# A graph transformer layer with experts: order of the second pass, of three small weight steps and of the first loads

### What is the reference?

```python
import jax
import jax.numpy as jnp

# x (6250, 256), src and dst (106250 edges, the first 6250 of them count); 4 heads of 64; 8 experts of 1024, top 2
def _layernorm(x, eps=1e-05):
    return (x - x.mean(-1, keepdims=True)) / jnp.sqrt(x.var(-1, keepdims=True) + eps)

def gnn(x, row, col, weight, attn_l, attn_r):
    xt = (x @ weight).reshape(-1, 4, 64)
    alpha_l = jnp.einsum('ehd,hd->eh', xt[row], attn_l)
    alpha_r = jnp.einsum('ehd,hd->eh', xt[col], attn_r)
    alpha = jax.nn.softmax(jax.nn.leaky_relu(alpha_l + alpha_r, 0.01), axis=1)
    tmp = jnp.einsum('nh,nhd->nd', alpha[:n], xt[col[:n]])
    return jnp.broadcast_to(tmp[:, None, :], (n, 4, 64)).reshape(n, 256)

def mix(x, Wqkv, Wproj, bproj, ln_g, ln_b, Wg1, bg1, Wg2, bg2):   # 8 heads of 32
    q, k, v = split(x @ Wqkv)
    k = jax.nn.softmax(k, axis=1)                                  # over all rows
    out = q @ (k^T v)                                              # per head
    xn = layernorm(x) * ln_g + ln_b
    gate = sigmoid(gelu(xn @ Wg1 + bg1) @ Wg2 + bg2)
    return out * gate @ Wproj + bproj

def ffn(xt, Wr, br, ln_g, ln_b, W1, b1, W2, b2):
    logits = xt @ Wr + br
    top_p, top_idx = jax.lax.top_k(softmax(logits), 2)
    weights = top_p / top_p.sum(-1, keepdims=True)
    y[e] = gelu((layernorm(xt) * ln_g[e] + ln_b[e]) @ W1[e] + b1[e]) @ W2[e] + b2[e]
    return sum over the two chosen e of weights * y[e]

xn = _layernorm(x)
x = x + gnn(xn, ...) + mix(xn, ...)
x = x + ffn(_layernorm(x), ...)
```

### What was edited?

- Second pass: `scaled2`, `norms` and the write of the normalised rows follow a table, `SCALED`: four units behind through unit step 8, then catching up to two behind by step 10. Two powers stand ahead of batch 8's gathers and two ahead of batch 9's (before: one and two more). Logits, alphas and mixes of batches 5 to 9 take other steps, and the first of them moves ahead of the pass.
- The value weights' column mean goes from the keys of tile 5 to those of tile 31, its subtraction from step 4 of the maximum to step 18.
- The loads of `attn_c` and `bproj_c` get a semaphore of their own, so the first products wait for three loads and not six. VectorE takes the statistics of tiles 0 to 2 ahead of centring the graph weights, TensorE the product `z` ahead of two sums, and GpSimd the first powers ahead of its wait for eight weight loads.

```diff
--- before.py
+++ after.py
@@ -151,14 +151,14 @@
         BATCHES = [(0, 1), (1, 3), (3, GT)] + [(g * GT, (g + 1) * GT) for g in range(1, NG)]
         batch_of = {t: i for i, (a, b) in enumerate(BATCHES) for t in range(a, b)}
         l_x = sems("l", " ".join(f"x{i}" for i in range(len(BATCHES))))
-        l_w, l_g, l_m, l_f, l_wv, l_b2 = sems("l", "w g m f wv b2")
+        l_w, l_c, l_g, l_m, l_f, l_wv, l_b2 = sems("l", "w c g m f wv b2")
         l_w2 = sems("l", " ".join(f"w2_{e}" for e in range(NE)))
         s_const, s_iota = sems("s", "const iota")
 
         p_dve, p_pe, p_wgc, p_wgts, p_wa, p_wkc, p_wps, p_wptc, p_wpx, p_wq1, p_wq2, p_wq, p_wvc = sems(
             "p", "dve pe wgc wgts wa wkc wps wptc wpx wq1 wq2 wq wvc")
-        DV = {'bc': 2, 'hg': 4, 'same': 5, 'ua': 7, 'wre': 8, 'wac': 10, 'uz': 11, 'wah': 12, 'wal': 13, 'bg1': 14, 'bp': 15, 'half': 16}
-        PEP = {'cm': 1, 'cen': 2, 's2': 3, 'wgt': 4, 'cenh': 5, 'lnb': 6, 'bpw': 7, 'z': 8, 'wk': 9, 'wpt': 10, 'wpe': 11, 'wv': 12}
+        DV = {'lnb': 1, 'hg': 3, 'same': 4, 'wre': 5, 'wac': 7, 'bc': 8, 'ua': 10, 'uz': 11, 'wah': 12, 'wal': 13, 'bg1': 14, 'bp': 15, 'half': 16}
+        PEP = {'cm': 1, 'cen': 2, 's2': 3, 'wgt': 4, 'cenh': 5, 'z': 6, 'lnb': 7, 'bpw': 8, 'wk': 9, 'wpt': 10, 'wpe': 11, 'wv': 12}
         a_xtr, a_xT, a_st, a_mv, a_va, a_rs, a_std, a_tab, a_hg, a_lx, a_mm, a_gelu, a_htr, a_hgT, a_xb, a_ln, a_pad = sems(
             "a", "xtr xT st mv va rs std tab hg lx mm gelu htr hgT xb ln pad")
         a_out = sems("a", "out0 out1")
@@ -199,8 +199,10 @@
         A1B_LOGITS, A1B_ALPHA, A1B_MIX = {24: 0, 38: 1}, {27: 0, 41: 1}, {30: 0, 44: 1}
         A2_LOGITS, A2_ALPHA, A2_MIX = {3: 2, 7: 3, 12: 4}, {3: 2, 7: 3, 12: 4}, {5: 2, 9: 3}
         A2_ADD = {11: 1}
-        BEFORE_GATHER = {8: 1, 9: 3}
-        B_LOGITS, B_ALPHA, B_MIX = {0: 5, 1: 6, 3: 7, 4: 8, 6: 9}, {1: 5, 2: 6, 4: 7, 5: 8, 7: 9}, {1: 5, 2: 6, 4: 7, 5: 8, 7: 9}
+        BEFORE_GATHER = {8: 2, 9: 4}
+        B_LOGITS, B_ALPHA, B_MIX = {0: 6, 3: 7, 4: 8, 7: 9}, {1: 6, 4: 7, 5: 8, 8: 9}, {0: 5, 1: 6, 4: 7, 5: 8, 8: 9}
+
+        SCALED = [0, 0, 0, 0, 1, 2, 3, 4, 5, 7, 9, 10, 11, 12, 13, 14]
 
         @block.sync
         def _(sp):
@@ -252,10 +254,10 @@
                     sp.wait_ge(g_addl, NB)
                     for t, a in ((br_sb, br), (flng_sb, flng), (flnb_sb, flnb), (b1_sb, b1)):
                         sp.dma_start(t, a).then_inc(l_f, 16)
-                if u >= 2:
-                    a, b = UNITS[u - 2]
+                for v in range(SCALED[u - 1] if u else 0, SCALED[u]):
+                    a, b = UNITS[v]
                     sp.wait_ge(b_xf, b)
-                    sp.dma_start(x4_t[:, a:b, :], xf[:, (u - 2) % 2, 0:b - a, :]).then_inc(b_xfd[(u - 2) % 2], 16)
+                    sp.dma_start(x4_t[:, a:b, :], xf[:, v % 2, 0:b - a, :]).then_inc(b_xfd[v % 2], 16)
             sp.wait_ge(s_zero, 1)
             sp.dma_start(out[NP:NP + P, :], zrow).then_inc(s_dummy, 16)
 
@@ -302,7 +304,7 @@
 
 
             pool.wait_ge(s_const, 12)
-            pool.wait_ge(l_m, 8 * 16)
+
             def inverse_spreads(i):
                 a, b = BATCHES[i]
                 pool.wait_ge(a_va, 2 * i + 2)
@@ -310,10 +312,11 @@
 
             for i in range(3):
                 inverse_spreads(i)
+            pool.wait_ge(l_m, 8 * 16)
             for g in range(NG):
                 a, b = g * GT, (g + 1) * GT
-                if g >= 1:
-                    inverse_spreads(g + 2)
+                if g + 3 < len(BATCHES):
+                    inverse_spreads(g + 3)
                 pool.wait_ge(a_st, b)
                 pool.wait_ge(a_xtr, (b + 1) // 2)
                 nc.gpsimd.tensor_tensor(xe[:, a:b, 2:2 + C], xe[:, a:b, 2:2 + C],
@@ -339,7 +342,7 @@
                 b, r = t // EB, t // EB % 2
                 if t % EB == 0 and b in BEFORE_GATHER:
                     inverse_spreads2(BEFORE_GATHER[b])
-                if t == 10:
+                if t == 18:
 
                     pool.wait_ge(p_pe, PEP["wv"])
                     nc.gpsimd.memset(headmask[:, :], 0.0).then_inc(s_mask, 1)
@@ -419,8 +422,8 @@
             for t, a in ((wr_sb, wr), (vec, vecs), (wg1_sb, wg1)):
                 act.dma_start(t if isinstance(t, bass.AP) else t[:], a).then_inc(l_w, 16)
             for s in range(2):
-                act.dma_start(attn_c[:, :, s], attn[0, 1 - s, :].rearrange("(f p) -> p f", p=P), allow_slow_non_contiguous=True).then_inc(l_w, 16)
-            act.dma_start(bproj_c[:, :], bproj[0, :].rearrange("(k p) -> p k", p=P), allow_slow_non_contiguous=True).then_inc(l_w, 16)
+                act.dma_start(attn_c[:, :, s], attn[0, 1 - s, :].rearrange("(f p) -> p f", p=P), allow_slow_non_contiguous=True).then_inc(l_c, 16)
+            act.dma_start(bproj_c[:, :], bproj[0, :].rearrange("(k p) -> p k", p=P), allow_slow_non_contiguous=True).then_inc(l_c, 16)
 
             def take_xT(j):
                 act.wait_ge(a_xtr, j + 1)
@@ -505,6 +508,7 @@
                 nc.scalar.activation(kall[:, a * C:b * C], kall[:, a * C:b * C], ACT.Exp).then_inc(k_exp, 1)
                 if i in A2_ALPHA:
                     alphas(A2_ALPHA[i])
+            alphas(5)
             act.wait_ge(p_dve, DV["half"])
             act.wait_ge(c_tr, 1)
             nc.scalar.copy(c2T[:, 0, :], bank[6][:, 0:C]).then_inc(c_c2T, 1)
@@ -545,8 +549,8 @@
                     a, b = UNITS[u - 1]
                     for t in range(a, b):
                         spreads(t)
-                if u >= 2:
-                    norms(u - 2)
+                for v in range(SCALED[u - 1] if u else 0, SCALED[u]):
+                    norms(v)
 
             act.wait_ge(s_diff, 1)
             nc.scalar.activation(tok[:, 4, :], tok[:, 3, :], ACT.Exp).then_inc(s_exp, 1)
@@ -614,22 +618,47 @@
                 ins.then_inc(s_r, 1)
                 dve.wait_ge(s_r, chained[0])
 
-            dve.wait_ge(l_w, 6 * 16)
+            def stats(t):
+                dve.wait_ge(l_x[batch_of[t]], 16)
+                if t >= 4:
+                    dve.wait_ge(a_mv, t - 3)
+                nc.vector.bn_stats(bnst[:, t % 4, :], xe[:, t, 2:2 + C]).then_inc(a_st, 1)
+                dve.wait_ge(a_st, t + 1)
+                nc.vector.bn_aggr(mv[:, t, :], bnst[:, t % 4, :]).then_inc(a_mv, 1)
+
+            def scales(i):
+                a, b = BATCHES[i]
+                dve.wait_ge(a_mv, b)
+                nc.vector.tensor_scalar(rsr[:, a:b, 0], mv[:, a:b, 1], EPS, None, ALU.add).then_inc(a_va, 1)
+                nc.vector.tensor_scalar(rsr[:, a:b, 1], mv[:, a:b, 1], EPS * EPS / (1 + EPS), None, ALU.add).then_inc(a_va, 1)
+
+            def spread_of(i):
+                a, b = BATCHES[i]
+                dve.wait_ge(a_rs, i + 1)
+                nc.vector.scalar_tensor_tensor(out=xe[:, a:b, 0], in0=mv[:, a:b, 1], scalar=EPS, in1=rsr[:, a:b, 0],
+                                               op0=ALU.add, op1=ALU.mult).then_inc(a_std, 1)
+
+            dve.wait_ge(l_w, 3 * 16)
             dve.wait_ge(s_const, 12)
             nc.vector.tensor_copy(lnb_bc, vec[:, 1, :].unsqueeze(2).to_broadcast([P, NK, P])).then_inc(p_dve, 1)
-            nc.vector.tensor_copy(bp_bc, bproj_c[:, :].unsqueeze(2).to_broadcast([P, NK, P])).then_inc(p_dve, 1)
             for k in range(NK):
                 nc.vector.tensor_scalar(wa[:, k, TAB:TAB + GH], wg1_sb[:, k, :], vec[:, 0, k:k + 1], RR, ALU.mult, ALU.mult).then_inc(p_dve, 1)
             nc.vector.tensor_tensor(same_d.rearrange("p (j d) -> p j d", j=2), ident[:, 0:DG].unsqueeze(1).to_broadcast([P, 2, DG]),
                                     ident[:, DG:P].unsqueeze(1).to_broadcast([P, 2, DG]), ALU.add).then_inc(p_dve, 1)
+            dve.wait_ge(p_pe, PEP["cm"])
+            nc.vector.tensor_tensor(wre[:, :, 0:NE], wr_sb[:, :, :], bank[7][:, 0:NE].unsqueeze(1).to_broadcast([P, NK, NE]), ALU.subtract).then_inc(p_dve, 1)
+            for i in range(2):
+                for t in range(*BATCHES[i]):
+                    stats(t)
+                scales(i)
+            dve.wait_ge(p_pe, PEP["cen"])
+            for k in range(NK):
+                nc.vector.tensor_tensor(wg_sb[:, k, :], wg_sb[:, k, :], bank[3][:, 0:C], ALU.subtract).then_inc(p_dve, 1)
+            dve.wait_ge(l_c, 3 * 16)
+            nc.vector.tensor_copy(bp_bc, bproj_c[:, :].unsqueeze(2).to_broadcast([P, NK, P])).then_inc(p_dve, 1)
             for s in range(2):
                 at = HG * LX + s * HG
                 nc.vector.tensor_tensor(uw[:, :, at:at + HG], hm[:, :, :], attn_c[:, :, s:s + 1].to_broadcast([P, NK, HG]), ALU.mult).then_inc(p_dve, 1)
-            dve.wait_ge(p_pe, PEP["cm"])
-            nc.vector.tensor_tensor(wre[:, :, 0:NE], wr_sb[:, :, :], bank[7][:, 0:NE].unsqueeze(1).to_broadcast([P, NK, NE]), ALU.subtract).then_inc(p_dve, 1)
-            dve.wait_ge(p_pe, PEP["cen"])
-            for k in range(NK):
```

(86 more changed lines are left out.)

### What did one profiled run look like?

The page is one execution under the profiler, slowest core; times in us unless marked ns, Lnnn a source line. Parts: engine busy times, 40 slices in busy tenths (PEclk is TensorE's granted clock), DMA queues, the critical chain, the costliest instruction groups (busy, mean ns, idle before and its releaser), DMA issues.

```text
span 1238.7 us, 24044 instructions
## 1 busy us (share of the span) xinstructions
PE 1129.1 (91%) x6656; PEld 969.1 (78%) x6657; DVE 367.1 (30%) x1066; ACT 526.9 (43%) x1560; POOL 492.5 (40%) x579
## 2 busy tenths in 40 slices
PE   7999799766956859999999999999999999999996
PEld 5667686433534539999999999999999999999995
DVE  4763793446666950111111111111111111111111
ACT  2655531234542954444444344434444443444341
POOL 3556774444210013343444344434434443444342
PEclk9999899888975989999999999999999999999998
DMA  8332213334550024556556555655565565556552
GB/s 255 106 105 74 55 51 108 110 119 138 178 186 0 1 81 162 173 190 188 170 178 193 179 169 185 190 175 173 190 187 170 177 194 180 169 183 192 175 174 51
DMA packets 76113, 183.71 MB, mean 148 GB/s; under 512 B 16753, under 2 KB 56049, under 8 KB 61489
## 3 DMA queue, kind: packets, MB, share of 16 engines
q1 hardware_dynamic: 50752, 148.18, 34.7%
q0 software_dynamic: 24080, 35.07, 12.5%
q10 hardware_dynamic: 1248, 0.08, 0.1%
HBM read 149.04 MB, written 34.27 MB: 148 GB/s over the span
## 4 chain that ended last, share of the span: by engine, by line
PE 83%; DVE 7%; POOL 3%; issue 3%; DMA 2%; ACT 1%; ACTq 0%; POOLq 0%; SPq 0%; DVEq 0%
PE bank L1231 30%; PE bank L1242 29%; PE bank L1007 10%; PE bank L1127 4%; PE bank L1095 3%; PE bank L1221 2%; PE bank L1213 2%; PE bank L1138 1%; POOL RING L353 1%; POOL RING L356 1%; DVE X L947 1%; DVE X L946 1%; PE bank L1002 1%; DVE RING L737 1%; DVE GM L739 1%
## 5 line engine op out<-in xcount | busy, mean ns | idle before, releaser
L1242 PE MATMUL bank<-KX,HGT 128*128 x1680 | 379.9, 379 | 0.0
L586 ACT ACTIVATE HGT<-bank,GM 128x128 f32<-128x128 f32 x840 | 228.7, 384 | 288.2 <-PE bank L1231 288.2
L1242 PEld LDWEIGHTS bank<-KX,HGT 128*128 128x128 f32 x1680 | 311.3, 190 | 38.1
L975 DVE TENSOR_TENSOR RING<-bank,X 128x256 f32<-128x256 f32 x105 | 44.6, 425 | 668.0 <-issue 353.2
L403 POOL DMA_INDIRECT rows_out<-RING,GM x105 | 168.5, 1605 | 112.0 <-POOL GM L399 81.4
L1231 PE MATMUL bank<-RING,GM 128*128 128x128 f32 x1696 | 200.3, 277 | 0.0
L1231 PEld LDWEIGHTS bank<-RING,GM 128*128 128x128 f32 x1696 | 196.0, 194 | 0.1
L1231 PE MATMUL bank<-RING,KX 128*128 128x128 f32 x1664 | 194.3, 275 | 0.0
L1231 PEld LDWEIGHTS bank<-RING,KX 128*128 128x128 f32 x1664 | 189.9, 192 | 0.0
L577 ACT ACTIVATE RING<-bank,GM 128x128 f32<-128x128 f32 x210 | 84.8, 454 | 165.3 <-PE bank L1221 165.3
L392 POOL DMA_INDIRECT RING<-x_table,GM x105 | 106.2, 1011 | 85.9 <-POOL GM L389 84.0
(11 more groups left out here) (216 smaller groups left out, 1064.1 us busy)
## 6 DMA issues: line engine op xcount, KB each, us to landing
KX<-w_in SPq DMA_DIRECT2D x60, 1024.0 KB, 4.8
GM<-w_in SPq DMA_DIRECT2D x53, 1024.0 KB, 4.8
xt_table<-KX SPq DMA_DIRECT2D x7, 1036.0 KB, 4.6
X<-x_in SPq DMA_DIRECT2D x6, 896.0 KB, 10.7
rows_out<-X SPq DMA_DIRECT2D x7, 512.0 KB, 3.0
x_table<-KX SPq DMA_DIRECT2D x7, 512.0 KB, 3.2
rows_out<-X SPq DMA_DIRECT2D x7, 384.0 KB, 2.5
x_table<-KX SPq DMA_DIRECT2D x7, 384.0 KB, 2.4
```

Source lines behind the costliest of these rows:

```text
L586: last = nc.scalar.activation(hidT[:, u, c * P:(c + 1) * P], bank[4 + 2 * u + c // HC][:, ds(c % HC * P, P)], ACT.Gelu, bias=b1_sb[:, ds(e ...
L1242: mm = nc.tensor.matmul(bank[1 + u][:, 0:C], hidT[:, u, c * P:(c + 1) * P], w2_all[:, ds(e * (2 * HC * C) + c * C, C)], start=(c == 0), st ...
```

### How fast was the old version?

| what | value |
|---|---|
| median of the timed runs | 1242.89 us |
| profiled execution, its own time | 1240.41 us |
| its span in the trace | 1238.7 us |
| PE busy | 1129.1 us (91%) |
| ACT busy | 526.9 us (43%) |
| POOL busy | 492.5 us (40%) |
| DVE busy | 367.1 us (30%) |
| mean granted TensorE clock | 0.959 |

### Faster or slower?

The kernel now needs 3.4% less time.

The changed kernel takes 1200.93 us, the median of 4 runs (1199.77 to 1201.75), beside 1243.24 us (1241.91 to 1243.80) of the kernel before: ratio 0.9661, 95% interval 0.9644 to 0.9677, so 42.3 us less. Its profiled execution took 1200.62 us with a span of 1198.9 us, 39.8 us less than the span before. The other 2.5 us lie in the execution of before that was profiled: it took 1240.41 us, 2.8 less than its kernel's median, and that of the changed kernel 0.3 less than its own.

A forecast was written before the change was run, and what follows sets the result against it. The prediction took VectorE's waits for powers queued behind GpSimd's gathers to bound the second pass. Second pass 31, mean 2.4 and start 2.5 sum to 36 us, so 1242.9 becomes 1207 us, range 1200 to 1216.

The forecast's parts named there:

- VectorE waits 38.4 us for powers and TensorE 26.6 us for the rows behind it: Second pass: VectorE stood 38.4 us in five waits for powers run after whole gather batches, TensorE 26.6 us for new rows.
- At most 35 us: Second pass: fourteen units at 16.07 us for two need 112.5 us, so it could end near 317 us, not 352.8.
- of which 4 are lost again: Second pass: 4 us taken off for GpSimd waiting for spreads and batch 8's logits coming as its rows land; 31 us kept.
- The lag (scaling four units behind), the powers and the earlier mixes were taken as one: Second pass: one gain of 31 us for the new order, with four units' lag and two powers ahead of each last batch.
- The mean of the value weights saves its 2.38 us of idle: Value weights' mean moves to where its load has long landed: TensorE's idle 2.38 us goes, the mean itself stays.
- The smaller set of first loads starts the work 1.6 us sooner: Kernel start: the last load still waited for was issued 1.6 us sooner than bproj; with reordered steps, 2.5 us taken.
- The tail of the pass and the experts do not change: After the second pass: last units scaled two behind as before, so the tail behind 352.8 us stays; expert part unchanged.
- The strongest way to slower: Second pass: gathers between powers waiting for spreads become a chain holding mixes and rows; statistics delay start 2 us; 1246 us; slower 0.04.

### Why was the prediction right?

The kernel became 42.3 us faster (1243.24 to 1200.93 us), and 36 us had been forecast, with a range of 1200 to 1216 us; the time lies 0.93 us inside its lower end. **The main cause is that VectorE no longer stands in the second pass for powers that GpSimd had queued behind a whole batch of gathers.** Those waits were 38.4 us before and are 3.2 us now; the pass fell from 156.26 to 120.28 us. With the second pass changed alone the kernel took 1205.95 us beside 1243.13, and its pass 120.31 us. With nothing changed but the scaling, which follows four units behind while gathers run and not two, it took 1213.92 us and the pass 127.55.

- *VectorE waits 38.4 us for powers and TensorE 26.6 us for the rows behind it; the new order frees them.* Right. The powers that it stood for take 1.4 to 1.7 us, but a batch of ten gathers ahead of one about 12.3. Only three of the five waits, 35.2 us, stood behind gathers; the other two, 3.2 us, are the last units' and are still there. The step leaves out that the waits fed themselves: VectorE, standing for a power, mixed the next batch late, and GpSimd stood 8.1 and 10.7 us for such mixes before it could gather again; all its waits for mixes were 37.1 us and are 7.2 now. With only the powers moved between single gathers, and neither lag nor another order of mixes, the pass fell by 18.5 us and the waits for powers to 7.9 us.
- *At most 35 us, of which 4 are lost again to GpSimd's waits for spreads and to logits that come as their rows land; 31 stay.* This is the step that missed, and the term is the 35. From the first mixed product to the last long chain's new rows the pass took 148.1 us before and 112.1 after, 36.0 less. The bound gave all 14 units the pace of 16.07 us for two, 112.5 us, which leaves 35.6. But in both kernels the first two units take 13.38 us, and the last new rows come 14.27 us behind the start of the last two, so a pass without any gap is 108.0 us and 40.1 were to be had. Of these 4.1 were lost, as much as had been taken off, and that is luck, since it went elsewhere: TensorE waited 2.57 us for gated values while VectorE added rows and mixed a batch, and the eight products behind that wait took 4.31 us in place of 2.85. Neither of the waits named came: GpSimd ran both powers straight behind batch 7's last gather (224.71 us), and VectorE took batch 8's logits at 245.15 us without a wait. The wait for rows showed only in partial versions of the change: with the later scaling alone VectorE waited 7.0 us for rows, and with only the powers moved between single gathers 14.0 us.
- *The lag (scaling four units behind), the powers and the earlier mixes were taken as one.* They are not a sum. The lag alone brought 28.7 us of the pass, everything but the lag 28.1, one more power ahead of each of two batches 13.2, and the powers between single gathers 18.5. Without the lag the first power is asked for 5.00 us too early rather than 12.34, since batch 7's gathers start 9.6 us into the pass and not 18.4. The earlier mixes were not tried alone.
- *The mean of the value weights saves its 2.38 us of idle.* About right. The stretch from the last table copy of the first pass to the first context product shrank by 2.6 us, in the mean of three traces with the new steps against five with the old; the mean's products still take 1.03 us, at 123.16 us in the version with the old second pass, with no wait ahead.
- *The smaller set of first loads starts the work 1.6 us sooner, and with the steps put in another order it is 2.5.* Right in the sum: the first projection starts 2.5 us sooner and the last table copy 2.7, in the mean of the same traces. Most of it is the loads: the first sum over a weight starts 2.3 us sooner in that mean (9.09 to 6.83 us), with no wait for a load ahead of it. The traces of before and after alone would have said 2.1 for the projection and 1.5 for the copy. With everything changed but the second pass, the kernel took 1236.32 us beside 1243.13.
- *The tail of the pass and the experts do not change.* Right: 8.18 us from the last long chain's new rows to the sorting in both, and 877.7 and 877.3 us from there to the end.

The strongest way to slower had been that gathers between powers become a chain of their own and the stall only changes its name, for 1246 us. Half of its mechanism exists: with the powers split between gathers, 14.0 us of waiting for rows took the place of 30.5 us of waiting for powers. The kernel still became 19.5 us faster.

The forecast's size was 6 us short: 5 us in the second pass, where 36.0 came instead of 31, and under 1 us at the start and the mean, where 5.3 came instead of 4.9; 1 us of the 42.3 is not located.

The prediction does not name TensorE's clock, but its pace comes from a stretch without gaps and so has the clock in it. The granted clock over the pass rose from 0.90 to 0.97, and the same 360 products kept TensorE busy for 112.18 us where it had been 119.43. That is 7.25 of the 36.0 us; the other 28.7 are idle time. In the kernel before, twelve products behind 8.33 us of idle took 5.41 us at a granted clock of 0.53, and 2.85 us where no gap stood ahead. The two parts were not tried apart.

### What carries over to other kernels?

Where an engine works in program order, a short operation that another engine waits for costs what stands ahead of it: here 1.4 to 1.7 us of power cost 12 to 13 us behind ten gathers. Let the consumer ask later by as much as the batch takes, or put the producer into a gap that the engine has anyway. Here the later request alone gave 28.7 of the 36.0 us of the pass, other places for the powers alone 13.2 and 18.5, and only the whole, with the earlier mixes, gave all of it. A pace for two units, multiplied, is too long for a pipeline that starts empty: count its first and last units from their rows. When such a wait goes, look at once for what it hid (here the landing of the gathered rows), and time a small edit near the start from several traces, as the start differed by up to 3.1 us between kernels that have it in common.

### What did the runs show of the hardware?

VectorE and GpSimd hold each other up on some operations. In the changed kernel a gather that otherwise issues in 0.95 us took 2.38 us beside VectorE's product of ring rows, and ended 0.83 us after that product; beside the reduction that follows, the gathers were quick again. The timeline of both engines, VectorE and GpSimd:

```profile
215.84 1.68 DVE L745 TENSOR_TENSOR RING<-RING,lg 128x1460 f32<-128x1460 f32 x1
215.97 2.38 POOL L356 DMA_INDIRECT RING<-xt_table,edges_i  x1 [0.30 <-issue]
217.55 2.64 DVE L747 TENSOR_REDUCE GM<-RING 128x365 f32<-128x1460 f32 x1
...
218.65 0.95 POOL L359 DMA_INDIRECT RING<-al_table,edges_i  x1 [0.30 <-issue]
```

The Trainium skill, in "SBUF — State Buffer", section "SBUF: two separate sides", says that GpSimd cannot write a DMA's descriptors while VectorE runs an operation in a 2-port mode, and that an operation with two inputs in SBUF blocks only a GpSimd operation that reads SBUF. The product here has two inputs, and the gather's row names `edges_i` among its own, so the trace agrees with the second rule; no run separates the two. The reduction shows no such effect.

It also goes the other way. In the kernel before, an addition of 7 numbers for each partition took 2.55 us on VectorE, where its twin took 0.16; it ended at 30.02 us, and GpSimd's large addition ended at 29.98, which fits a hold until then; this is one row, and no run tests it:

```profile
26.26 3.72 POOL L319 TENSOR_TENSOR X<-X,bp_ext 128x1792 f32<-128x1792 f32 x1 [3.62 <-PE bank L1002]
...
27.47 2.55 DVE L661 TENSOR_SCALAR rsr<-mv 128x7 f32<-128x7 f32 x1
29.93 0.16 DVE L662 TENSOR_SCALAR rsr<-mv 128x7 f32<-128x7 f32 x1
```

A gather's row ends before its data are there. In the kernel before with only the powers moved between single gathers, batch 7's last gather ended at 240.09 us and the logits that waited for it started at 242.36, 2.27 us later:

```profile
239.14 0.95 POOL L356 DMA_INDIRECT RING<-al_table,edges_i  x1 [0.32 <-issue]
...
242.36 0.18 DVE L717 TENSOR_TENSOR lg<-RING 128x20 f32<-128x20 f32 x1 [2.55 <-DMA RING<-al_table,edges_i]
```

The Trainium skill, in "Perfetto Trace Analysis", section "DMA Instruction — SWDGE (GPSIMD)", says that the profiler's end of such an instruction is the end of descriptor generation and not of the movement; the 2.27 us agree with that.

The first eight products with the projection's weights took 3.75 to 5.17 us in the eight traces, and 2.68 us from the next group on. Why was not tried.
